# Splitting q and k of batch 0 by VectorE in 1024-column pairs, with all casts on ScalarE, and loading the k stacks in three pieces

**Profiler page.** One profiled execution on the slowest core, in us unless ns is written; L12 is line 12 of the kernel. 1 busy time (PEld: TensorE's weight loads), 2 busy tenths in 40 slices (PEclk: granted clock), 3 DMA queues, 4 the chain that ended last, 5 costly groups with the idle time before them and its releaser, 6 DMA issues.

```text
span 1132.7 us, 20031 instructions
## 1 busy us (share of the span) xinstructions
PE 1041.9 (92%) x5244; PEld 688.3 (61%) x5244; DVE 839.9 (74%) x1973; ACT 803.4 (71%) x1318; POOL 240.9 (21%) x338
## 2 busy tenths in 40 slices
PE   6399999899998669999999999999998998899997
PEld 3122222222224448888888888888885777677875
DVE  8634444334433869999999999999996887598897
ACT  5289999799995447787777887778874443266665
POOL 6577766444452200000000000000005112000000
PEclk9799999899998879999999999999999998799999
DMA  3446766566664056666666666666621000133321
GB/s 101 142 148 228 235 217 220 189 204 202 208 207 146 1 229 244 232 240 253 239 240 231 244 247 245 237 231 240 250 112 57 1 2 1 33 111 128 98 97 37
DMA packets 89781, 190.41 MB, mean 168 GB/s; under 512 B 8588, under 2 KB 53260, under 8 KB 79500
## 3 DMA queue, kind: packets, MB, share of 16 engines
q1 hardware_dynamic: 89748, 190.04, 48.6%
HBM read 154.03 MB, written 35.98 MB: 168 GB/s over the span
## 4 chain that ended last, share of the span: by engine, by line
PE 77%; DVE 9%; DMA 4%; ACT 3%; issue 3%; SPq 2%; POOL 2%; ACTq 0%; DVEq 0%; POOLq 0%
PE bank L1253 26%; PE bank L1266 15%; PE bank L1123 9%; PE bank L1260 8%; PE bank L1105 6%; PE bank L1108 5%; DMA k_stack<-k_parts 2%; ACT ring L891 2%; PE bank L1355 1%; PE bank L1134 1%; DVE xn L1446 1%; POOL m_norm L783 1%; PE bank L1339 1%; DVE stats L1434 1%; DMA ring<-c_rows 1%
## 5 line engine op out<-in xcount | busy, mean ns | idle before, releaser
L891 ACT ACTIVATE ring<-bank,minus_bound 128x1024 f32<-128x1024 f32 x256 | 271.2, 1113 | 38.8 <-PE bank L1108 20.2
L1253 PE MATMUL bank<-xh,w_parts 128*128 128x512 f32 x896 | 277.1, 391 | 1.8 <-DVEq L1655 1.8
L951 ACT ACTIVATE bank<-bank 128x512 f32<-128x512 f32 x320 | 186.6, 583 | 90.1 <-PE bank L1253 90.1
L1669 DVE TENSOR_TENSOR bank<-bank,ring 128x512 f32<-128x512 f32 x320 | 223.9, 700 | 29.3 <-DMA ring<-c_rows 6.5
L1266 PE MATMUL bank<-hh,w_parts 128*128 128x512 f32 x776 | 239.7, 390 | 0.0
L1661 DVE TENSOR_TENSOR hl<-bank,hh 128x512 fp32r<-128x512 f32 x321 | 218.7, 681 | 0.1
L1529 DVE TENSOR_TENSOR bank<-bank,corner 128x128 f32<-128x128 f32 x256 | 76.6, 299 | 180.8 <-PE bank L1108 180.2
L945 ACT ACTIVATE hh<-bank 128x512 fp32r<-128x512 f32 x321 | 191.3, 596 | 2.7 <-DVE bank L1669 2.6
L1253 PEld LDWEIGHTS bank<-xh,w_parts 128*128 128x128 f32 x896 | 167.8, 188 | 38.0 <-DVEq L1655 2.3
L1253 PE MATMUL bank<-xl,w_parts 128*128 128x512 f32 x448 | 174.9, 390 | 0.0
L1266 PEld LDWEIGHTS bank<-hh,w_parts 128*128 128x128 f32 x776 | 145.9, 188 | 30.9 <-ACT hh L945 0.4
(11 more groups left out here) (293 smaller groups left out, 1162.5 us busy)
## 6 DMA issues: line engine op xcount, KB each, us to landing
ring<-c_rows SPq DMA_DIRECT2D x80, 1024.0 KB, 5.0
w_parts<-w_pairs SPq DMA_DIRECT2D x160, 128.0 KB, 2.5
w_pairs<-xh SPq DMA_DIRECT2D x16, 768.0 KB, 7.6
q_stack<-q_parts SPq DMA_DIRECT2D x64, 144.0 KB
k_stack<-k_parts SPq DMA_DIRECT2D x64, 144.0 KB
w_pairs<-xl SPq DMA_DIRECT2D x16, 512.0 KB, 3.9
ring<-c_rows SPq DMA_DIRECT2D x16, 512.0 KB, 4.6
big<-in_w_exp SPq DMA_DIRECT2D x16, 384.0 KB, 8.2
```

Source lines behind the costliest of these rows:

```text
L891: act.activation(ring[:, c % RING * S:(c % RING + 1) * S], wide[c % 2][:], ACT.Exp, bias=minus_bound[:]).then_inc(exp_done, 1)
L951: act.activation(bank(4 + c % ZB), bank(4 + c % ZB), ACT.Silu).then_inc(silu_ready, 1)
L1253: ins = pe.matmul(out_, w[i], x_[j], start=start and k == 0, stop=stop and k == 2, skip_group_check=not start)
L1669: dve.tensor_tensor(bank(4 + c % ZB), bank(4 + c % ZB), cb[u][:, g * GW:(g + 1) * GW], ALU.mult).then_inc(hid_ready, 1)
```

**Timings so far.**

| what | value |
|---|---|
| time, median of 3 runs | 1138.83 us (1135.21 to 1140.82) |
| the profiled execution | 1134.39 us, span 1132.7 us |
| mean granted clock of TensorE | 0.967 |
| PE busy | 1041.9 us (92%) |
| VectorE busy | 839.9 us (74%) |
| ScalarE busy | 803.4 us (71%) |
| GpSimd busy | 240.9 us (21%) |
| the exponential, L891, 128x1024, 256 times | 271.2 us, 1113 ns each |

**Reference program.**

```python
q = x @ Wq
k = x @ Wk
v = x @ Wv
latent_kv = (k + v) @ W_down_kv
k_rec = latent_kv @ W_up_k
v_rec = latent_kv @ W_up_v
qh, kh, vh = (heads(q), heads(k_rec), heads(v_rec))
scores = jnp.einsum('bhqd,bhkd->bhqk', qh, kh) * scale      # scale = 1 / sqrt(128)
scores = jnp.clip(scores, -CLAMP, CLAMP)
decay = jnp.exp(-LAMBDA_DECAY * TIME_STEP * jnp.abs(idx[:, None] - idx[None, :]))
scores = jnp.clip(scores * decay[None, None, :, :], -CLAMP, CLAMP)
attn = jax.nn.softmax(scores, axis=-1)
out = jnp.einsum('bhqk,bhkd->bhqd', attn, vh)
...
x = x + attention(layernorm(x)); x = x + moe_160_experts(layernorm(x))
x = x + memory_layer(layernorm(x)); x = x + moe_8_experts(layernorm(x))
```

**Change tried.** For batch 0, VectorE now makes the products and the subtractions of both q and k, in one instruction of 1024 columns for both versions (w = 0 and 1), where each engine did two of 512 before; ScalarE makes every rounding to bf16, also 1024 columns at a time; GpSimd does nothing of batch 0. q is stored part by part as soon as a part is there. GpSimd makes the first two late parts ahead of the flag that opens the loop, and the other six in the first six turns. The squares for the bound on the scores are made in one instruction a group, all of them behind the casts. Each k stack is loaded by three transfers of 24 lines in place of one of 72, so a head's stacks are eight transfers. An index table of 1920 columns shrinks to one of 128. Parts left out: moved buffers, renamed semaphores, the other branch of the loop.

```diff
-        folded = [[decay[:, k * GW:(k + 1) * GW] for k in range(3)] + [unfold[:, 0:GW]],
-                  [xn[:, :, :].rearrange("p t d -> p (t d)")[:, k * GW:(k + 1) * GW] for k in range(4)]]
-        qk_sq = [[unfold[:, k * GW:(k + 1) * GW] for k in (1, 2)], [evac[k][:] for k in range(2)]]
+        folded_q, folded_k = [[t.rearrange("p (w t) -> p w t", w=2) for t in pair] for pair in (
+            (decay[:, 0:S], xn[:, :, :].rearrange("p t d -> p (t d)")[:, 0:S]),
+            (unfold[:, 0:S], xn[:, :, :].rearrange("p t d -> p (t d)")[:, S:2 * S]))]
+        qk_sq = [big[:, (5 + u) * S:(6 + u) * S].rearrange("p (w t) -> p w t", w=2) for u in range(2)]
...
+        q_folds = ((1, 2, 4), (3, 5, 6))
...
@@ -479,27 +483,30 @@
                     sp.dma_start(q_stack[v][u][0:PAIRS * HD, :], bass.AP(q_dram[v].tensor, n * (3 * HD * S),
                                                                          [[S, 3 * HD], [0, 3], [1, S]]))\
                         .then_inc(stacks_loaded[u], 16)
-                    sp.dma_start(k_stack[v][u][0:PAIRS * HD, :], bass.AP(k_dram[v].tensor, n * (3 * HD * S),
-                                                                         [[0, 3], [S, 3 * HD], [1, S]]))\
-                        .then_inc(stacks_loaded[u], 16)
                     for i in range(3):
+                        sp.dma_start(k_stack[v][u][i * 3 * HD:(i + 1) * 3 * HD, :],
+                                     bass.AP(k_dram[v].tensor, n * (3 * HD * S), [[S, 3 * HD], [1, S]])).then_inc(stacks_loaded[u], 16)
...
+            def rows_of(drams, g, w):
+
+                return drams[w][g // 2 * H:(g // 2 + 1) * H, :, :, g % 2 * GW:(g % 2 + 1) * GW]
+
+            def store_k(g, w, part, saved):
+
+                sp.dma_start(rows_of(k_dram, g, w).rearrange("h d i t -> (h d) i t"), part).then_inc(saved, 16)
 
             for g in range(2):
-                for s_ in range(4):
-                    if s_ == 0:
-                        sp.wait_ge(parts_ready, g + 1)
-                    if s_ >= 2:
-                        sp.wait_ge(folded_ready, 6 * g + 4 + s_ - 1)
-                    store_part(g, s_, parts[g][:, s_, :, :], parts_saved)
+                for i in range(3):
+                    if i < 2:
+                        sp.wait_ge(q_cast, 2 * g + i + 1)
+                    else:
+                        sp.wait_ge(q_folded, q_folds[g][2])
+                    for w in range(2):
+                        sp.dma_start(rows_of(q_dram, g, w)[:, i, :, :], parts[g][:, w, i, :]).then_inc(parts_saved, 16)
+                sp.wait_ge(k_folded, 3 * g + 3)
+                for w in range(2):
+                    store_k(g, w, parts[g][:, 2 + w, :, :], parts_saved)
             sp.wait_ge(parts_saved, 2 * 8 * 16)
...
                 sp.wait_ge(late_ready, k + 1)
-                store_part(2 + k // 4, k % 4, late_parts[k], late_saved)
+                g, w = 2 + k // 4, k % 2
+                if k % 4 < 2:
+                    for i in range(3):
+                        sp.dma_start(rows_of(q_dram, g, w)[:, i, :, :], late_parts[k][:, i, :]).then_inc(late_saved, 16)
+                else:
+                    store_k(g, w, late_parts[k], late_saved)
...
@@ -525,7 +537,9 @@
                     next_heads(i, whole)
                     if i == 0:
                         store_late(0)
-                    store_late(i + 1)
+                        store_late(1)
+                    if i < 6:
+                        store_late(i + 2)
                 sp.wait_ge(late_saved, 2 * 8 * 16)
...
-            pool.wait_ge(folds_ready, 1)
-            for g in range(2):
-                pool.wait_ge(k_ready, g + 1)
-                if g:
-                    pool.wait_ge(xnT_ready, G)
-                for w in range(2):
-                    pool.tensor_tensor(folded[g][2 + w], qk_f[g][:, 1, :], fold[:, w, g * GW:(g + 1) * GW], ALU.mult).then_inc(folded_ready, 1)
-                for w in range(2):
-                    pool.wait_ge(part_cast, 4 * g + w + 1)
-                    pool.tensor_tensor(folded[g][2 + w], folded[g][2 + w], parts[g][:, 2 + w, 0, :], ALU.subtract)\
-                        .then_inc(folded_ready, 1)
-                for w in range(2):
-                    pool.wait_ge(part_cast, 4 * g + 2 + w + 1)
-                    pool.tensor_tensor(parts[g][:, 2 + w, 2, :], folded[g][2 + w], parts[g][:, 2 + w, 1, :], ALU.subtract)\
-                        .then_inc(folded_ready, 1)
-            pool.wait_ge(bound_sq, 1)
-            pool.tensor_tensor(bound[0:1, 1:2], bound[0:1, 0:1], root[0:1, 0:1], ALU.pow).then_inc(bound_root, 1)
-
...
+
+            pool.wait_ge(k_ready, 3)
+            pool.wait_ge(k_folded, 6)
+            late_part(0)
+            late_part(1)
+            pool.wait_ge(bound_sq, 1)
+            pool.tensor_tensor(bound[0:1, 1:2], bound[0:1, 0:1], root[0:1, 0:1], ALU.pow).then_inc(bound_root, 1)
...
             with pool.If(fast == 1):
                 begin_heads()
-                late_part(0)
                 for i in range(7):
-                    two_heads(i, fast_products, i + 1)
+                    two_heads(i, fast_products, i + 2 if i < 6 else None)
...
-            def cast(g, i):
-
-                for w in range(2):
-                    act.wait_ge(folded_ready, 6 * g + 2 * i + w + 1)
-                    act.activation(parts[g][:, 2 + w, i, :], folded[g][2 + w], ACT.Copy).then_inc(part_cast, 1)
+            def cast_q(g, i):
+
+                act.wait_ge(q_folded, q_folds[g][i])
+                act.activation(parts[g][:, 0:2, i, :], folded_q[g], ACT.Copy).then_inc(q_cast, 1)
+
+            def cast_k(g, i):
+
+                act.wait_ge(k_folded, 3 * g + i + 1)
+                act.activation(parts[g][:, 2:4, i, :], folded_k[g], ACT.Copy).then_inc(k_cast, 1)
 
             def square(g):
 
                 act.wait_ge(k_ready, g + 1)
                 if g >= 2:
                     act.wait_ge(sq_psum, 2 * (g - 1))
-                for w in range(2):
-                    act.activation(qk_sq[g % 2][w], qk_f[g][:, w, :], ACT.Square,
-                                   accum_out=qk_sums[:, w * G + g:w * G + g + 1]).then_inc(qk_sq_ready, 1)
+                act.activation(qk_sq[g % 2], qk_f[g], ACT.Square, accum_out=qk_sums[:, g:g + 1]).then_inc(qk_sq_ready, 1)
 
             take_xnT(0)
             take_xnT(1)
             take_qk(0)
             take_xnT(2)
+            cast_q(0, 0)
+            cast_k(0, 0)
             take_qk(1)
+            cast_q(0, 1)
+            cast_k(0, 1)
             take_xnT(3)
-            cast(0, 0)
+            cast_q(1, 0)
             take_v(0)
             take_qk(2)
-            cast(0, 1)
+            cast_k(1, 0)
             take_v(1)
+            cast_q(1, 1)
+            cast_k(1, 1)
             take_qk(3)
-            square(0)
-            cast(1, 0)
+            for g in range(G):
+                square(g)
             take_v(2)
-            square(1)
-            cast(1, 1)
-            square(2)
             take_v(3)
-            square(3)
 
...
-                        pe.wait_ge(stacks_loaded[u], i * 64 + 64 * (1 + c // (2 * QT)))
+                        pe.wait_ge(stacks_loaded[u], i * 128 + 128 * (1 + c // (2 * QT)))
...
-            dve.wait_ge(folds_ready, 1)
-            for g in range(2):
+            def twice(ap):
+
+                return bass.AP(ap.tensor, ap.offset, [list(ap.ap[0]), [0, 2], [1, GW]])
+
+            def fold_q(g):
+
                 dve.wait_ge(q_ready, g + 1)
                 if g:
-                    dve.wait_ge(xnT_ready, G)
-                for w in range(2):
-                    link.sign(dve.tensor_tensor(folded[g][w], qk_f[g][:, 0, :], fold[:, w, g * GW:(g + 1) * GW], ALU.mult))
-                link.wait()
-                for w in range(2):
-                    link.sign(dve.tensor_copy(parts[g][:, w, 0, :], folded[g][w]))
-                link.wait()
-                for w in range(2):
-                    link.sign(dve.tensor_tensor(folded[g][w], folded[g][w], parts[g][:, w, 0, :], ALU.subtract))
-                link.wait()
-                for w in range(2):
-                    link.sign(dve.tensor_copy(parts[g][:, w, 1, :], folded[g][w]))
-                link.wait()
-                for w in range(2):
-                    ins = dve.tensor_tensor(parts[g][:, w, 2, :], folded[g][w], parts[g][:, w, 1, :], ALU.subtract)
-                    if w == 0:
-                        link.sign(ins)
-                link.wait()
-                ins.then_inc(parts_ready, 1)
+                    dve.wait_ge(xnT_psum, G)
+                dve.tensor_tensor(folded_q[g], twice(qk_f[g][:, 0, :]), fold[:, :, g * GW:(g + 1) * GW], ALU.mult).then_inc(q_folded, 1)
+
+            def fold_k(g):
+
+                dve.wait_ge(k_ready, g + 1)
+                dve.tensor_tensor(folded_k[g], twice(qk_f[g][:, 1, :]), fold[:, :, g * GW:(g + 1) * GW], ALU.mult).then_inc(k_folded, 1)
+
```

(135 more changed lines are left out.)

**Outcome.** Run time went down by 1.7%.

The changed kernel took 1117.2 us (median of 4 runs, 1116.32 to 1117.8) beside 1138.53 us before: the ratio on record is 0.9832, 95% interval 0.9807 to 0.9857, so 1.7% faster. The profiled executions have spans of 1115.8 and 1132.7 us, 16.9 us apart. The medians are 21.3 us apart: the kernel before spreads over 5.6 us here (1135.21 to 1140.82), and its profiled execution, 1134.39 us, is faster than all of these four runs. What follows accounts for the 16.9 us.

The account below looks back on a forecast made before the run. A serial prologue (split, stores, stack loads) was taken to bound the kernel. First scores 10 us earlier, with loop gains and SyncE losses about cancelling, gave 1129 us, range 1119 to 1139.

Parts of the forecast that it names:

- The prologue's split: Ahead of the first scores: twelve VectorE operations of 1.25 us, last k part near 33.5 us, data landed near 38, 9.7 saved.
- The contention behind it: In the old split: two 512-column operations take 1.30 us undisturbed, casts about twice that beside GpSimd.
- The landing of a k stack: Stack loads: 6.91 us from issue to landing, blamed on few DMA engines, falls to some 3 us, 3.5 to 4 less.
- Eight issues instead of four: SyncE's stack loads for a head: four more issues at 0.6 to 0.8 us each, 2 to 3 us more.
- First scores near 47 us, just behind the flag: End of the prologue: first scores near 47 us, 10 us earlier; the flag near 45 just fits.
- no net gain in the loop: Loop over heads: 1 to 3 of 5 us of k stack waits may go, a like amount be lost to SyncE.
- The strongest loss that was named: In the loop, 0.75 us issues fill SyncE, stacks come late, 16 us lost: 1146 us; slower given 0.11.

**Why the direction was right and the size wrong.**

**The main cause, stated outright.** The change saves 12.3 us ahead of the first scores (45.1 instead of 57.4 us) and 5.5 us in the loop over heads, in the profiled executions. The first part comes mainly from taking GpSimd off VectorE's back. Before, both split at once and slowed one another: with the split of k (GpSimd's work and ScalarE's casts for it) left out of the old kernel, VectorE's unchanged instructions took 11.0 us instead of 22.5 and the first scores came 11.2 us earlier. Giving GpSimd work again beside the new split stretched VectorE's 1024-column operations from 1.22 to 2.2 to 2.3 us and brought the first scores 9.6 us later. Now VectorE makes the products and subtractions of q and k together in 14.5 us. The second part is a single stall of the old loop, worth 6.2 us, which earlier stores of batch 1's late parts and faster stack loads each remove. The forecast, 1129 us, was 9.8 us below the time before; it had 10 us for the first part and nothing for the second.

- **The prologue's split: right, a little too small.** The last part was expected near 33.5 us with operations of 1.25 us; it came at 31.85 with 1.22. The data was expected in DRAM near 38 us and the first stack load started at 36.12. That is 11.6 us saved instead of 9.7.
- **The contention behind it: right, its size for casts read too small.** The prediction set two 512-column operations at 1.30 us where GpSimd was idle, and the casts beside it at twice that. But 1.30 us is a pair of products or subtractions; a pair of casts takes 0.76 us with GpSimd idle and took 2.81 beside it, over three times as long. The Trainium skill, page "SBUF — State Buffer", section "Who interferes with whom", says that VectorE and GpSimd share a port pair held for a whole instruction, that two-input operations in SBUF contend with GpSimd's reads, and that a VectorE cast may take the pair as well. The runs agree: beside GpSimd an operation of 1.22 us takes 2.2 to 2.3, and a cast of 0.38 us took 1.4.
- **The landing of a k stack: right, but worth little in the whole.** It was put down to an outermost step of three served by few DMA engines, 6.91 us falling to about 3. Three loads of 24 lines landed after 2.55 us; one load of the same 72 lines with 24 outermost after 3.14 (its lines lie in another order, so the scores pair the wrong parts). So it is the order of the dimensions and not the size. With the three outermost, a mean share of 0.19 of the 16 DMA engines was busy while k stacks alone were landing, which is three; with the 24 outermost it was 0.46. The Trainium skill, page "DMA: Bandwidth & Descriptors", section "Rules for kernel authors", says that a leading zero-stride broadcast of c copies confines a transfer to at most c engines; the share of 0.19 agrees, with c = 3.
- **Eight issues instead of four: mis-sized.** They were priced at 0.6 to 0.8 us each, 2.4 to 3 us more a head. An issue of 24 lines takes 0.364 us (median) where one of 72 took 0.742, so the eight take about 4.6 us (36.12 to 40.7) where four took 3.4 (47.73 to 51.1): 1.2 us more a head. SyncE's waits for the end of a head's scores, which are its free time in the loop, fell from 94.8 to 61.6 us, and TensorE's matmuls waited for no stack. (The 94.8 us are 3.5 us for each of the 27 waits, and 3.0 for each of the 32 heads, where the prediction had 3.3 a head.)
- **First scores near 47 us, just behind the flag: 2 us too late.** They came at 45.17, and it is the flag that releases them: with the k stacks in one slow load again the first scores still started at 45.0. The flag was set at 43.3, where about 45 was expected. GpSimd's two late parts ended at 42.3, and the square root that it makes for the flag began at 42.5, so they did fit, with next to nothing to spare.
- **The step that failed: no net gain in the loop.** The forecast let 1 to 3 us of k stack waits go and gave a like amount back to SyncE. The loop got 5.5 us shorter, and nothing was given back. The missed term was one single wait: ahead of turn 7 of the 16 turns, SyncE waited for the last late store of batch 1 to land, 7.1 us, then loaded stacks the last of which took 6.7 us from issue to landing, and TensorE stood idle for 4.6 us and came back at half clock. Turns 7 and 8 together took 6.2 us longer than two undisturbed ones of 18.0. Those 4.6 us were most of the 5.3 us of k stack waits in the loop, so they were one event and not a small toll in every turn. With GpSimd making two late parts ahead of the loop's flag, the last store is issued at 162 us, a turn ahead of that wait. With the late parts alone made and stored a turn earlier in the old kernel, the wait and the 6.2 us went, and the loop took 290.3 us instead of 294.1 (1131.5 us, ratio 0.9955). That is 3.8 us and not 6.2, as this kernel lost time in its first two turns, at a lower clock and for one late stack. With the k stacks alone in three loads each it took 287.6 (1124.5 us, 0.9908), for then the stacks land early enough behind the same wait.
- **Why the parts don't add up.** The k stacks in three loads gain 0.9% in the old kernel; everything but these loads gains 1.4%; all together gain 1.7%. Both remove the same stall of the loop, and the 2.9 us which the loads save ahead of the first scores vanish once the flag is what releases them.
- **What is left open.** The medians are 21.3 us apart, 11.5 more than the forecast's 9.8. Of these 11.5, the traces give 2.3 to the start, 5.5 to the loop and take 0.9 back behind it; the remaining 4 to 5 us lie between the medians and the two traces, which are 16.9 us apart, and their cause is open. The old kernel's runs spread over 5.6 us or more, the new one's over 1.5. The last k store of batch 0 took 3.5 us in some executions and 5.2 to 5.3 in others, which may be a part of that spread. How often other stalls occur in the runs that have no trace was not seen. The strongest loss that was named, SyncE too full to deliver stacks (1146 us; its own terms, 10 us won and 16 lost, give 1145), did not occur.

**What to carry to other kernels.**

Before moving work to GpSimd to relieve VectorE, compare VectorE's own durations with GpSimd at work and idle: here VectorE, with ScalarE doing the casts, was through both halves in 14.5 us, and needed 22.5 us for one half while GpSimd worked on the other. Read a total of waits with its count and its longest: 5.3 us in 2 waits, one of 4.6, is one event with a cause of its own at one place, and it can be looked up. Its cost can exceed the wait (6.2 us here), which the lengths of the turns show. Write a broadcast load with the copied lines outermost rather than the repeat, and before counting the gain of a faster load, look at what else holds up the work behind it: here the flag came last.

**What the runs showed of the hardware that was not expected.**

- The issue of a stack load on SyncE's queue takes less time with fewer lines: 0.364 us (median) for 24 lines of 2 KB, 0.742 us for 72. Three small loads in a row cost 1.34 us, not three times 0.74. The size in bytes doesn't set it: a store of 384 KB was issued in 0.62 us.
- With the three stepping outermost, a load of 72 lines kept a mean share of 0.19 of the 16 DMA engines busy, three of them; the same bytes with the 24 outermost, 0.46.
- TensorE did not regain its clock at the same pace after each start of the loop: after 0.50 from 45 to 50 us it was granted 0.66 in the next 5 us in the changed kernel and 0.88 in the same kernel with one load a stack, where the kernel before had 0.53 and then 1.00 from 57 to 67 us. It shows in the first turn: 20.1, 19.3 and 18.4 us, which is nearly the size of some of the gains compared here. The cause was not tried.

```profile
50.00:55.00 5.00, 5.00 (x27) 1.52 (x20) 0.64 (x3) 3.00 (x3) 4.71 (x6) 0.66 0.00 0
```

The line is of the changed kernel, with the columns of the stretches shown before. TensorE is busy throughout, with 27 matmuls, where the 5 us that follow hold 33 in 4.81 us at a granted clock of 1.00.
